# Expert rows gathered by quarters of their columns and turned by VectorE instead of TensorE

## The diff under test

The first stage writes a row of `xn1` with its two halves interleaved: column c of half k lands at 2c + k. The index list `source` gets four columns for each slot, one for each quarter a of the partitions: the token number times 4, plus the quarter of the columns (0 to 3) that partition p, in quarter p // 32, is to hold. To have the right tokens on each partition, 16 small matmuls (`spread`) copy the quarter a of the partitions of the slot table to all four quarters. A slot is then gathered by four indirect DMAs of 128 pieces of 256 bytes where one with 128 rows of 1 KB stood, and one VectorE instruction for each slot turns it in 32x32 blocks straight into `xT`. The transposes on TensorE and the ScalarE copies are gone, for the mixed slots too. VectorE turns job n+1 after unit 2 of job n. A gather of a pair waits for the turn of the job before it; for the single slots the lanes alternate, and the wait is one job looser. A mixed slot's gathers come behind those of the job. In the routing stage, `slot_token` is computed before `owners()`, and `source` after `spread`.

```diff
         "slot": np.tile(np.arange(slots), (P, 1)),
+        "quarter": p[:, None] // BLOCK,
         "token": p[:, None] + P * np.arange(nt)[None, :] - T // 2,
...
         logits, weight = sb("logits", [P, NT, E]), sb("weight", [P, 2, NT])
-        place, source = sb("place", [P, 2, NT], I32), sb("source", [P, SLOTS], I32)
+        place, source = sb("place", [P, 2, NT], I32), sb("source", [P, P // BLOCK, SLOTS], I32)
         expert = sb("expert", [P, PAIRS + ONES + MIXED * SPLIT], I32)
...
     V = semaphores(nc, "sr", "xt0 xt1 xt2 ha hb hc ga gb gT y yo yst0 yst1 w2"
-                             " v e0 e1 x0 x1 pt eq hot token rows mm src")
+                             " v e0 e1 x0 x1 pt eq hot token rows mm slot spread src")
     lead = [nc.alloc_semaphore(f"lead{L}") for L in LANES]
...
     bA, bB, bC, bR, pfx, ptot, psrc = bqv, bxk, bS[:, 0], bS[:, 1], bP[:, 0], bP[:, 1], bY
+    pspread = bY[:, P:P + SPLIT * SLOTS].rearrange("p (a n) -> p a n", a=SPLIT)
     with memory(nc, "sr") as (sb, ps):
...
         hot = [{"r": sb(f"r_is{L}", [P, Q, P], F16), "s": sb(f"slot_is{L}", [P, Q, SLOTS], F16)} for L in range(3)]
-        token = sb("token", [P, Q])
+        token, slot_token = sb("token", [P, Q]), sb("slot_token", [P, SLOTS])
         flat = mask[:].rearrange("p e t -> p (e t)")
...
+    def by_half(xn):
+        return xn[:].rearrange("p (c k) -> p k c", k=KC)
...
+    def spread(e):
...
+        e.wait_ge(V["slot"], 1)
+        for a in range(SPLIT):
+            for b in range(SPLIT):
+                o = e.matmul(pspread[BLOCK * b:BLOCK * b + BLOCK, a], ident[:, BLOCK * a:BLOCK * a + BLOCK],
+                             slot_token[:], start=True, stop=True)
+        o.then_inc(V["spread"], 1)
...
                 for k in range(KC):
-                    o = e.transpose(bP[:, 0, k * P:(k + 1) * P], B[i % 2]["xn1"][:, k * P:(k + 1) * P], ident)
+                    o = e.transpose(bP[:, 0, k * P:(k + 1) * P], by_half(B[i % 2]["xn1"])[:, k], ident)
                 o.then_inc(S["x1p"], 1)
...
         for q in range(EARLY, NG + 1):
+            if q == FIRST_HOT + 4:
+                spread(e)
             for g in tile(q, 0, NG):
...
                 e.wait_ge(V["src"], 1)
-                ex_tensor(e, "first")
             result(e, q - 1)
...
                 weigh()
+                e.wait_ge(V["mm"], G)
+                e.tensor_scalar(slot_token[:], psrc[:, 0:SLOTS], float(T // 2), None, ALU.add).then_inc(V["slot"], 1)
                 owners()
             if q == FIRST_HOT + 3:
-                e.wait_ge(V["mm"], G)
-                e.tensor_scalar(source[:], psrc[:, 0:SLOTS], float(T // 2), None, ALU.add).then_inc(V["src"], 1)
+                e.wait_ge(V["spread"], 1)
+                e.tensor_scalar(source[:], pspread, float(SPLIT), K["quarter"], ALU.mult, ALU.add).then_inc(V["src"], 1)
         e.wait_ge(V["src"], 1)
...
                     e.wait_ge(S[f"xno{i % 2}"], 16 * (i // 2))
-                norm_apply(e, S, "3", i, d["ln3"], XO[i % RO][:], d["xn1"][:])
+                norm_apply(e, S, "3", i, d["ln3"], chunks(XO[i % RO][:], KC),
+                           by_half(d["xn1"]))
             for i in tile(s, 3, NT):
...
     assert F % P == 64 and KF == UNITS
-    S = semaphores(nc, "ex", "xTp xT h si g y yo yst wa wb"
+    S = semaphores(nc, "ex", "xT h si g y yo yst wa wb"
                              " pos ang trnq trn hi mid lo ahead red cs cst"
-                             " mpad mxa mxTp mxT mst mread mh0 mh1 msi0 msi1 mg0 mg1 mgTp mgTa mgTb my myo myst")
+                             " mpad mxa mxT mst mread mh0 mh1 msi0 msi1 mg0 mg1 mgTp mgTa mgTb my myo myst")
     S |= {f"xa{L}": lead[L] for L in LANES}
...
+        quarters = xn1.rearrange("t (b n) -> (t b) n", n=KC * BLOCK)
...
+        def gather(e, rows_in, slot, done):
...
+            for a in range(SPLIT):
+                e.indirect_dma_start(rows_in[:, a * KC * BLOCK:(a + 1) * KC * BLOCK], None, quarters,
+                                     bass.IndirectOffsetOnAxis(ap=source[:, a, slot:slot + 1], axis=0)).then_inc(done, 16)
...
+        def lane(n):
...
+            return (0, 1) if n < PAIRS else ((n - PAIRS) % 2,)
...
             for n in range(n0, n1):
+                if n >= 1:
+                    e.wait_ge(S["xT"], n if n <= PAIRS else n - 1)
+                for q, i in zip(lane(n), slots_of(n)):
+                    gather(e, xa[q], i, S[f"xa{q}"])
                 for i in slots_of(n):
...
                         if m >= 1:
-                            e.wait_ge(S["mxTp"], m)
-                        e.indirect_dma_start(M["xa"], None, xn1, bass.IndirectOffsetOnAxis(
-                            ap=source[:, SLOTS + m:SLOTS + m + 1], axis=0)).then_inc(S["mxa"], 16)
-                if n >= 1:
-                    e.wait_ge(S["xTp"], n)
-                for q, i in enumerate(slots_of(n)):
-                    e.indirect_dma_start(xa[q][:], None, xn1, bass.IndirectOffsetOnAxis(
-                        ap=source[:, i:i + 1], axis=0)).then_inc(S[f"xa{q}"], 16)
+                            e.wait_ge(S["mxT"], m)
+                        gather(e, M["xa"], SLOTS + m, S["mxa"])
...
-            for m in mixed(h, 0):
-                e.wait_ge(S["mxa"], 16 * m + 16)
-                if m >= 1:
-                    e.wait_ge(S["myo"], m)
-                for k in range(KC):
-                    o = e.transpose(mb[1][:, k * P:(k + 1) * P], M["xa"][:, k * P:(k + 1) * P], K["ident"])
-                o.then_inc(S["mxTp"], 1)
             for m, n in fill_of(h):
...
                     e.wait_ge(S["mxT"], m + 1)
+                    if m >= 1:
+                        e.wait_ge(S["myo"], m)
                 if n == 2:
...
             four = mb[0].rearrange("p (c x n) -> p c x n", x=2, n=P)
-            for m in mixed(h, 0):
-                e.wait_ge(S["mxTp"], m + 1)
-                e.copy(M["xT"], chunks(mb[1][:, 0:C], KC)).then_inc(S["mxT"], 1)
             for m in mixed(h, 2):
...
             four = mb[0].rearrange("p (c x n) -> p c x n", x=2, n=P)
+            for m in mixed(h, 0):
+                e.wait_ge(S["mxa"], 16 * SPLIT * (m + 1))
+                if m >= 1:
+                    e.wait_ge(S["mh1"], m)
+                turned(e, M["xT"], M["xa"]).then_inc(S["mxT"], 1)
             for m in mixed(h, 2):
...
+        def turned(e, dst, rows_in):
...
+            return e.transpose(dst.rearrange("p k (a i) -> p a k i", i=BLOCK),
+                               rows_in.rearrange("p (a i k) -> p a k i", k=KC, i=BLOCK))
...
-            for q in range(width(n) // P):
-                e.wait_ge(S[f"xa{q}"], 16 * (n + 1))
+            for q in lane(n):
+                e.wait_ge(S[f"xa{q}"], 16 * SPLIT * (n + 1 if n < PAIRS else PAIRS + (n - PAIRS) // 2 + 1))
             if n >= 2:
-                e.wait_ge(S["yo"], n - 1)
-            for q in range(width(n) // P):
-                for k in range(KC):
-                    o = e.transpose(yb[q][:, C + k * P:C + (k + 1) * P], xa[q][:, k * P:(k + 1) * P], K["ident"])
-            o.then_inc(S["xTp"], 1)
+                e.wait_ge(S["h"], UNITS * (n - 1))
+            for x, q in enumerate(lane(n)):
+                o = turned(e, xT[n % 2][:, :, x * P:(x + 1) * P], xa[q][:])
+            o.then_inc(S["xT"], 1)
...
         def tensor(e, part):
-            if part == "first":
-                rows_turned(e, 0)
             if part == "last":
...
                         mixed_products(e, slots_of(n)[0])
-                    if u == 3 and n + 1 < JOBS:
-                        rows_turned(e, n + 1)
                     if u == UNITS - 1 and n < PAIRS:
...
-        def rows_copied(e, n):
-            e.wait_ge(S["xTp"], n + 1)
-            for q in range(width(n) // P):
-                o = e.copy(xT[n % 2][:, :, q * P:(q + 1) * P], chunks(yb[q][:, C:2 * C], KC))
-            o.then_inc(S["xT"], 1)
...
                 later.wait(e)
-                rows_copied(e, 0)
                 for m in range(AHEAD):
...
                         tables_on_scalar(e, slots_of(n)[0])
-                    if u == 3 and n + 1 < JOBS:
-                        rows_copied(e, n + 1)
                     if u == UNITS - 1 and n < PAIRS:
...
                 fetch(e, m, 1, "wb")
+            rows_turned(e, 0)
             for n in range(JOBS):
...
                     fetch(e, m + AHEAD, 1, "wb")
+                    if u == 2 and n + 1 < JOBS:
+                        rows_turned(e, n + 1)
                     for h in slots_of(n)[0:1] if u == 2 else slots_of(n)[1:2] if u == UNITS - 1 else ():
...
                         if n < PAIRS:
```

## What the kernel has to compute

```python
xt = layernorm(x).reshape(-1, 256)              # 4096 tokens; xn1 in the kernel
scores = softmax(xt @ gate_w.T)                 # 8 experts
topk_w, topk_i = top_k(scores, 2)
comb = zeros((4096, 8)).at[arange(4096)[:, None], topk_i].add(topk_w)
for e in range(8):                              # 704 hidden columns each
    y = y + comb[:, e:e+1] * ((silu(xt @ w1[e]) * (xt @ w3[e])) @ w2[e])
x = x + layernorm(y.reshape(B, S, D) + swiglu(x, sw1, sw2, sw3))
```

## Where the time went without the edit

| what | us |
|---|---|
| time, median of 3 runs | 1390.2 (1388.33 to 1390.49) |
| the profiled execution: its own time, and its span | 1390.61, 1388.8 |
| PE, DVE, ACT, POOL busy over the span | 1349.2, 926.1, 702.4, 571.9 |
| PE busy in 360 to 500 us, in 500 to 768 us | 140.00 of 140.00, 267.80 of 268.00 |
| DVE busy in the same stretches | 65.62, 143.03 |
| POOL busy in the same stretches | 17.93, 36.27 |
| transposes of gathered rows outside the mixed slots (`wa_Y`, `wa_Z`) | 120, from 341.5 to 853.3 |
| granted clock of TensorE in 341 to 856 us, share of full speed | 1.00 |

### Its profile

How to read it: one execution, slowest core, us unless ns; L and a number is a source line. 1 busy time by engine, 2 the same in 40 slices (tenths; PEclk the granted TensorE clock), 3 DMA queues, 4 the chain that set the end, 5 groups by cost and what they waited for, 6 DMA issues and landing times.

```text
span 1388.8 us, 36608 instructions
## 1 busy us (share of the span) xinstructions
PE 1349.2 (97%) x12548; PEld 1132.0 (82%) x12548; DVE 926.1 (67%) x2284; ACT 702.4 (51%) x1886; POOL 571.9 (41%) x1080
## 2 busy tenths in 40 slices
PE   7999999999999999999999999999999999999995
PEld 6888888787887878787878789877888888888885
DVE  4888888486245464545455543366888888888764
ACT  4666666313444434443444454344566666666653
POOL 3566565314111111111111010655777777777443
PEclk9999999999999999999999999999999999999998
DMA  5443444253111111111111112441121112111000
GB/s 160 120 119 115 117 130 131 73 177 128 42 43 39 50 43 43 43 50 43 39 46 43 38 45 93 148 150 58 46 64 48 59 59 71 48 53 54 10 9 31
DMA packets 106743, 99.88 MB, mean 72 GB/s; under 512 B 14208, under 2 KB 97920, under 8 KB 106560
## 3 DMA queue, kind: packets, MB, share of 16 engines
q1 hardware_dynamic: 98944, 78.92, 18.4%
q0 software_dynamic: 6240, 17.05, 4.3%
q10 hardware_dynamic: 1376, 1.57, 0.3%
HBM read 63.68 MB, written 33.82 MB: 70 GB/s over the span
## 4 chain that ended last, share of the span: by engine, by line
PE 91%; DVE 3%; issue 2%; ACT 2%; POOL 1%; DVEq 0%; DMA 0%; ACTq 0%; POOLq 0%
PE wa_P L1224 10%; PE wa_Y L1236 6%; PE wa_qv L1224 6%; PE wa_Z L1236 5%; PE wa_xk L1224 4%; PE la_E L1726 4%; PE la_G L1599 3%; PE wa_Y L459 2%; PE la_E L1841 2%; PE wa_xk L510 2%; PE wa_S L1120 2%; PE wa_S L446 2%; PE wa_qv L519 2%; PE la_E L1731 2%; PE wa_qv L522 2%; PE la_O L1599 2%
## 5 line engine op out<-in xcount | busy, mean ns | idle before, releaser
L1058 POOL DMA_INDIRECT slot_xa<-xn,source x60 | 61.5, 1024 | 444.1 <-PE wa_Z L1210 358.2
L1094 ACT COPY lane_w<-w 128x256 f32 x204 | 78.9, 387 | 55.5 <-issue 53.1
L1224 PE MATMUL wa_P<-ex_xT,lane_w 128*128 128x256 f32 (+1 forms) x476 | 98.1, 358 | 0.1
L1224 PEld LDWEIGHTS wa_P<-ex_xT,lane_w 128*128 128x128 f32 x476 | 80.4, 190 | 11.8 <-issue 3.2
L1094 DVE COPY lane_w<-w 128x256 f32 x204 | 58.4, 286 | 45.4 <-issue 37.6
L1893 DVE TENSOR_TENSOR la_em<-la_E,consts 128x512 f32<-128x512 f32 x128 | 79.1, 681 | 4.2 <-PE la_E L1841 3.9
L2203 POOL DMA_INDIRECT la_a<-yg,place x64 | 65.3, 1020 | 37.9 <-issue 14.4
L1418 POOL TENSOR_TENSOR la_ln_rs<-la_ln_ve,consts 128x1 f32<-128x1 f32 x128 | 74.3, 581 | 10.7
L1268 ACT COPY ex_yo<-wa_Y 128x256 f32<-128x256 f32 x34 | 12.7, 372 | 125.1 <-PE wa_Z L1236 107.3
L1111 DVE COPY stage<-w 128x768 f32 (+1 forms) x96 | 50.6, 527 | 28.2 <-issue 27.5
L1414 POOL TENSOR_SCALAR la_ln_ve<-la_ln_mv 128x1 f32<-128x1 f32 x128 | 29.5, 230 | 96.1 <-DVE la_ln_mv L1407 89.7
(11 more groups left out here) (369 smaller groups left out, 3938.0 us busy)
## 6 DMA issues: line engine op xcount, KB each, us to landing
w<-in_w SPq DMA_DIRECT2D x32, 320.0 KB, 3.7
yg<-ex_yo SPq DMA_DIRECT2D x26, 256.0 KB, 2.1
w<-in_w SPq DMA_DIRECT2D x16, 384.0 KB, 4.3
wa_xa<-in_x SPq DMA_DIRECT2D x32, 128.0 KB, 2.1
x<-wa_xo SPq DMA_DIRECT2D x32, 128.0 KB, 1.7
xn<-wa_xn SPq DMA_DIRECT2D x32, 128.0 KB, 1.9
xn1T<-wa_x1T SPq DMA_DIRECT2D x32, 128.0 KB, 2.1
tables<-ex_cs SPq DMA_DIRECT2D x16, 256.0 KB, 2.0
```

The lines of the kernel that those rows point to most:

```text
L1058: e.indirect_dma_start(xa[q][:], None, xn1, bass.IndirectOffsetOnAxis(ap=source[:, i:i + 1], axis=0)).then_inc(S[f"xa{q}"], 16)
L1094: (e.tensor_copy(dst, src) if k else e.copy(dst, src)).then_inc(S[done], 1)
L1224: o = e.matmul(hb[m % len(hb)][:, x * w:(x + 1) * w], lanes[:, m % RING, k, x * P:(x + 1) * P], xT[n % 2][:, k, 0:w], start=(k == 0), stop ...
```

## Timing with the edit

Run time stayed within half a per cent, up by 0.41%.

The changed kernel takes 1393.8 us (median of 7 runs, 1392.99 to 1399.26), the kernel before 1390.2 us (1386.35 to 1391.7). The ratio is 1.0041, with a 95% interval of 1.0028 to 1.0053: slower by 0.4%. A second measurement gave 1393.92 against 1390.27 us, 1.0034 (1.0020 to 1.0049).

The account below looks back on a forecast made before the run. The prediction took TensorE to set the pace of the experts, without gaps. It summed -14.3 (transposes) + 1.2 (`spread`) + 8.1 (start) + 1 (rest) = -4, so 1386 us, between 1378 and 1402, with chance 0.56 for faster.

Parts of the forecast that it names:

- The saving: Experts on TensorE: removing 132 transposes at 0.108 us gains 14.3 us, all on the path; the hidden ScalarE copies bring nothing.
- VectorE gets 66 turns of perhaps 0.4 us, which its idle half takes in: Experts on VectorE: the turns that replace the transposes fit into its idle time, with no term in the sum.
- The start: Before the first experts: TensorE waits some 4 us for job 0's rows and another 4 us for job 1's; 8.1 us in the sum.
- 1.2 us on `spread`: Ahead of the experts on TensorE: 16 added matmuls at about 0.07 us each, guessed from a transpose, cost about 1.2 us.
- The chain of eight gathers and the turn: Gathering a pair: 8 issues of 1.25 us, 2.8 us to land and 0.8 us of turning, 13.6 us against about 5.
- +1 for the rest: Pairs after the start: gathers at 13.6 us just keep up with 14.6 us of matmuls, mixed slots included; 1 us allowed.
- The strongest way to the other side: Gathers in the pairs: issues take 1.7 us, a pair needs 17.2, TensorE waits; about 1415 us. Chance of slower overall: 0.28.

## Review

### Why the prediction was wrong

I forecast 1386 us and a faster kernel; it took 1393.8 us and was slower. The main cause is that VectorE's queue was full at the unit where it copies a mixed slot's weights: between the result of job 0 and that of job 25 the change gained 6.1 us where 11.9 were to be had, and with one of those four copies moved to ScalarE it gained 11.4. GpSimd's drain at the end, 2.9 us longer, and a first stage 0.8 us slower were not in the sum at all; the start cost less than I had put on it.

- **The saving was right.** 132 transposes at 0.108 us were to give 14.3 us. A pair without a mixed slot's copies takes 14.68 us and took 15.12: 0.44 us for four of them. With VectorE relieved of one copy in four of the mixed slots' weights, the 25 jobs from the first result to that of job 25 took 420.8 us, against 432.2 before the change; 98 transposes of pairs and 12 of mixed slots at 0.108 us make 11.9.
- **The step that failed: "VectorE gets 66 turns of perhaps 0.4 us, which its idle half takes in".** The size was right (0.436 us each), the idle share was true (47% busy from 360 to 500 us before, 53% after), and the reading of it was wrong. VectorE is busy in lumps. At the unit where a mixed slot's weights are copied it has four copies of 0.56 us and the arithmetic of a table in its queue. Before the change its last copy was done 0.1 us before TensorE wanted it; now the turns stand ahead of the copies, TensorE comes sooner, and it waits for up to 1.42 us. In 25 jobs 6.1 us were gained where 11.9 were to be had. With each turn done twice the kernel took 8.8 us more (1402.7 us), 5.7 of them in these 25 jobs; with one copy moved to ScalarE it took 6.3 us less (1387.6 us), and the waits for the copies fell from 5.6 to 0.4 us. With twice the gather buffers the 25 jobs took the same 426.1 us. Those three together settle it for the pairs.
- **The single jobs lost to the same engine.** Of their 22 transposes, 2.4 us, 0.6 us were gained where the clock did not fall (71.2 us for 71.8 between the results of job 25 and job 33). TensorE's waits for VectorE's gates among the experts grew from 2.2 to 4.0 us, by 1.8.
- **The start was foreseen, and priced too high.** I put 8.1 us on the late rows of jobs 0 and 1, and 1.2 us on `spread`. Measured: 0.8 us for `spread` and what stands around it, and 5.1 us more to job 0's result: 2.6 and 0.8 us of waits, and about 1.7 us because TensorE's clock stood at half its rate for 3.4 us behind the first of them. In an execution where the clock did not fall there, the second wait was 2.6 us and the stretch as long. The chain of eight gathers and the turn took 12.6 us for the 13.6 that I had; the waits were shorter than 4 us each since the gathers landed in 2.4 us, and since the first of them began as far ahead of the shared product behind it as before the change (3.8 us), where I had it 1 us later. With job 0 alone turned by TensorE the kernel took 1387.6 us, 6.3 us less, 3.6 of them in this stretch.
- **The end was not thought of.** GpSimd's drain at the end of the program took 9.99 us for 7.05, and little else runs by then: 2.9 us on the end. The kernel before with its gathers cut in four, which has as many indirect DMAs of the same size and none of the rest, has the same 9.99 us.
- **The interleaved rows were not priced.** The first stage is 0.8 us slower: with the clock low early on in both, the changed kernel is at 332.09 us where the one before is at 331.28. The weight loads of its 64 transposes take 0.200 us for 0.140; that this is the cause is likely and not shown, as no run has the interleaving alone.
- **The clock was not thought of.** A stream without gaps had kept TensorE at full clock from about 20 us to 960 us in the profiled execution before. Taking the granted clock of each timed run, (1 - clock) x span is 8.3 us in the median of 22 runs before and 11.1 us in 10 runs after. That is an estimate, good to a step of 0.001 in the clock, which is 1.4 us (17 and 18 other runs of the kernel before give 6.9 us), and part of it overlaps the waits: at the start the low clock cost nothing over the wait that it replaced. But the time goes by it from run to run: the changed kernel took 1390.08 us at 0.995 and 1397.95 at 0.990. Which wait costs clock changes from execution to execution. Job 27, whose product waits for a gate of VectorE for 2.2 us, took 12.22 and 12.30 us in two executions in which the clock fell behind that wait, and 10.61 in two variants in which it did not.
- **A block of code came late in the profiled executions.** TensorE's stream lost 200 instructions, and one of its 16 KB packets then fell, at a bad place, into the burst of weight loads behind the experts: 1.0 to 3.4 us of waiting in six profiles, none with the stream made as long as before or with the burst taken apart. That the packet held the awaited instructions is inferred. Those two edits did not lower the medians (1395.7 and 1393.6 us against 1393.9), so how much of it timed executions have is not settled; the profiled one owes it 3.4 us, and an estimate of 3.4 us more by the clock, which then stood at half its rate for 6.8 us.
- **The terms together.** The forecast was -14.3 for the transposes, +1.2 for `spread`, +8.1 for the start and +1 for the rest: -4. Measured in profiles, with no fall of the clock behind the start: -6.1 and -0.6 in the jobs, +5.1 at the start, +0.8 for `spread`, +0.8 in the first stage and +2.9 at the end, which makes +2.9; the medians are 3.6 apart. Clock and code are what is left for the difference, and neither is settled for the timed executions.
- **The strongest way to the other side did not occur.** An issue was to take 1.7 us. It stayed at 1.25 us with four times the packets, and the kernel before with the gathers cut in four ran its pairs in 432.22 us, as without.

### What to carry to other kernels

Before work goes to an engine that is half idle, look at its queue at the point where the work will stand, and at who waits for what comes behind it: half idle on average can be full where it matters. Where one engine runs without gaps, a wait can cost more than its length, as the clock may fall behind it (it fell behind some of the waits here and not behind others of the same length), so a change that saves on that engine must be charged for each wait that it opens, the one at the start of a stage above all. A gather in four parts can be free in the steady state and still be paid at the start, where nothing covers its length, and at the end, where the issuing engine drains.

### What the runs showed of the hardware

- GpSimd's last DRAIN was longer with more indirect DMAs in the program: 7.05 us at 130, 9.66 us at 322, 9.99 us at 328, the same to 0.01 us in seven kernels with 328. It does not go by the count alone: with four gather buffers it was 9.33 us at 328 and at 322.
- VectorE turns 128x256 fp32 in 32x32 blocks, with a stride of two elements on the side that it reads, in 0.436 us (0.401 to 0.452). The Trainium skill, "Vector Engine (DVE) Microarchitecture Reference", section 3.8, says that the transpose sustains one element per cycle per lane; at the 0.96 GHz that the Trainium skill gives in "VectorE: DVE Perf Modes", Specifications, that is an estimate of 0.27 us for 256 elements, and the 0.17 us on top fit a fixed cost of an instruction, which no run here takes apart.
- 128 pieces of 256 bytes are issued in the same time as 128 rows of 1 KB: 0.947 us each in the median of either kernel, 1.25 us from start to start.
- TensorE stood for 3.4 us between two matmuls of one group with no semaphore to wait for, while a 16 KB packet of instructions moved among loads that kept the DMA engines over 90% busy; the program had no such wait when its stream was 200 instructions longer. That TensorE starved for its own code is the likeliest reading, and no run proves it.
- Reading a 128x128 fp32 tile with a stride of two elements made TensorE's weight load for a transpose 0.200 us long, for 0.140 us.
